# Two attentions in four-row-group tiles: 32 rows a head, dense projections, scores over four banks, new step orders

## The chip, the cores and the metric

One Trainium2 chip, eight cores. Each core takes two of the sixteen sequences and holds all the weights; the cores do not talk to each other. The time is device microseconds of the slowest core. A core has TensorE (PE; its weight loads are PEld), VectorE (DVE), ScalarE (ACT), GpSimd (POOL) and SyncE (SP), which issues DMAs. Each engine runs its own queue in order and waits on semaphores. PSUM has 8 banks of 128 x 512 fp32 values; PE writes there, DVE and ACT read there.

## The reference

Every sequence has 512 tokens of 256 features. Six blocks follow one another, each added to x (the letters are those of the kernel's steps):

```python
x = x + 0.5 * L0_ffn(layernorm(x))   # A: coupling network, three cycles
x = x + L0_attn(layernorm(x))        # B
x = x + 0.5 * L0_ffn(layernorm(x))   # C
x = x + 0.5 * L1_ffn(layernorm(x))   # D
x = x + L1_attn(layernorm(x))        # E, then E2: up and down product
x = x + 0.5 * L1_ffn(layernorm(x))   # F
```

The two attentions, cut to what matters:

```python
# B: 16 heads of 16 content and 32 rotary features, causal
kv_c = x @ W_kv; kv_c = kv_c * rsqrt(mean(kv_c ** 2) + EPS) * g_kv; q_c = x @ W_q
k = concat([heads(kv_c @ W_kdec), rope(heads(x @ W_krope))])
q = concat([heads(q_c @ W_qdec), rope(heads(q_c @ W_qrope))])
out = softmax(causal(q @ k.T / sqrt(48))) @ heads(kv_c @ W_vdec)
# rope(x) = x * cos + concat([-x2, x1]) * sin
# E: 16 heads of 16 features, each head with its own stride over the keys
STRIDES = [1, 1, 2, 2, 2, 2, 4, 4, 4, 4, 8, 8, 8, 8, 16, 16]
out[h] = softmax(q[h] @ k[h, ::stride].T / 4) @ v[h, ::stride]
```

## The kernel before

The work of a core is cut into some 700 named steps such as `0:exp.B.1.2` (sequence 0, step exp, block B, group 1, round 2). Four strings, `ORDER_PE`, `ORDER_DVE`, `ORDER_ACT` and `ORDER_POOL`, list by hand which steps an engine does in which order; each engine walks its list and semaphores keep the order between engines. The two sequences run staggered, so that the attention of one stands beside the feed-forward of the other.

Attention goes by groups of four heads. A head lies in 64 rows (`HEAD_ROWS`), two heads (a pair) in a tile of 128 rows and 512 tokens. In block B the rows of a head are 32 rotary ones, 16 of content, one that carries the softmax shift, and padding; values are kept as a high and a low part in fp32r, for three products (high-high, low-high, high-low). In block E the rows hold content twice, and one product does for all three.

- `turn` (block B, per group and per k or q, two pairs each): PE projects (`rope`, `keys_of`; keys by 32-column matmuls of `w_krope` and `w_kdec`, queries by `w_query`, 128 columns). DVE multiplies by sine (L998) and cosine (L999) and shuffles rows (L1001, `rotate`). POOL adds (L1434), ACT writes the high part (L1267 keys, L1269 queries), POOL subtracts for the low part (L1440).
- `content` (block E): PE projects with 32-column matmuls of `w_qk`, ACT writes a masked high part to `SCRATCH` (L1281), DVE the rest to `QK` (L1012).
- `max` (`maxima`, three rounds a group in B): PE computes coarse scores, with two banks per pair; in B the causal mask is added as a product of bf16 tiles (`mask_twice`, `ident_twice`). DVE takes row maxima (L1029 E, L1035 B). `shift`: PE transposes the maxima, DVE writes them into the queries' tile (L1045).
- `exp` (`exponents`): PE computes scores, two banks per pair, and ACT takes the exponential into `PR` (L1315, two buffers); in B POOL clears the masked triangle (L1449). `sum` multiplies by the values, `divide` transposes and normalizes.

Pairs of banks 0-1 and 2-3 are taken in turn for scores, bank 4 is for sums, and banks 5 to 7 are taken in turn by everything else:

```python
pairs_of_banks, single_banks, held = [0, 2], [5, 6, 7], []
```

So a round of four heads takes both pairs, each with its own signal when full and when read. Every matmul of the kernel but the transposes is on line 568 (`mm`), the transposes are on 581 and 595.

## Time and profile before

| | |
|---|---|
| median of 3 runs | 649.86 us (649.68 to 649.96) |
| span of the profiled execution, slowest core (2) | 648.3 us |
| spans of the 8 cores | 642.0 to 648.3 us |
| busy: PE, DVE, ACT, POOL | 512.6, 350.4, 289.6, 168.9 us |
| chain of waits: PE, DVE, ACT, POOL, issue | 53%, 21%, 13%, 6%, 5% |
| DMA | 10.76 MB; 0.90 busy in the first 27 us, 0.30 in the next 27, near 0 after |

Busy time says how long an engine works, the chain which of it stands on the way to the end; a group's line tells what one operation costs in this kernel. On PE a fp32 matmul leaves two records (two passes), an fp32r or bf16 one leaves one.

### The profile page before, as it was taken

To read this page: it belongs to the slowest core of one execution; us is meant where nothing else is said; L and a number is where in the kernel's file an instruction comes from. 1 tells how busy PE (TensorE), PEld (TensorE's weight loads), DVE (VectorE), ACT (ScalarE), POOL (GpSimd) and SP (SyncE) were. 2 spreads that over 40 slices of the span, in tenths; PEclk is the share of its full clock that TensorE was granted. 3 is DMA by queue.
4 is the path that set the end of the run, shared out by engine and by line. 5 is a ranking of instruction groups with operands and counts; after the bars stand their busy time and mean duration, and the time that the engine had idled before them with its cause. 6 is when DMAs were issued, how large, how long until landed. Compare 5 with 4: busy or idle time off the path is not lost.

```text
span 648.3 us, 8841 instructions; the slowest of 8 cores (642.0 to 648.3 us)
## 1 busy us (share of the span) xinstructions
PE 512.6 (79%) x3276; PEld 325.2 (50%) x3276; DVE 350.4 (54%) x795; ACT 289.6 (45%) x519; POOL 168.9 (26%) x169
## 2 busy tenths in 40 slices
PE   3897848867869859887886789886789999968954
PEld 2674326434545336463553536643434677436842
DVE  5216494646732775646364833458644544675245
ACT  2555125544225314493667244465654241673204
POOL 3600291241432841604213130001100040116020
PEclk9989778985959959999699799899699989988976
DMA  8910000000000000000000000000000000000000
GB/s 216 286 64 1 0 1 1 2 0 1 1 0 2 1 1 1 1 1 0 2 2 2 0 2 1 1 1 1 2 1 1 1 1 0 2 1 17 1 16 33
DMA packets 7226, 10.76 MB, mean 17 GB/s; under 512 B 976, under 2 KB 5648, under 8 KB 7184
## 3 DMA queue, kind: packets, MB, share of 16 engines
q1 hardware_dynamic: 7184, 10.20, 5.5%
q8 instruction: 27, 0.44, 0.3%
q14 instruction: 15, 0.12, 0.1%
HBM read 9.15 MB, written 1.05 MB: 16 GB/s over the span
## 4 chain that ended last, share of the span: by engine, by line
PE 53%; DVE 21%; ACT 13%; POOL 6%; issue 5%; DMA 1%; SPq 0%; DVEq 0%; POOLq 0%; ACTq 0%
PE ps L568 47%; ACT PR L1315 4%; PE ps L595 3%; DVE MX L1035 3%; POOL SCRATCH L1434 3%; PE ps L581 3%; DVE SCRATCH L1001 2%; DVE SCRATCH L998 2%; DVE other L1080 2%; ACT other L1340 2%; POOL QK L1440 2%; DVE XN L953 2%; DVE stats L945 1%; DVE SCRATCH L999 1%; ACT L1315 1%
## 5 line engine op out<-in xcount | busy, mean ns | idle before, releaser
L568 PE MATMUL ps<-QK 64*128 64x256 f32 (+5 forms) x692 | 96.6, 385 | 36.8 <-DVE MX L1035 15.4
L1397 POOL TENSOR_TENSOR rstd<-var,neg_half 128x2 f32<-128x2 f32 (+1 forms) x34 | 25.9, 762 | 289.5 <-DVE var L938 272.6
L568 PEld LDWEIGHTS ps<-QK 64*128 64x128 f32 x692 | 61.0, 207 | 72.8 <-issue 49.9
L1315 ACT ACTIVATE PR<-ps 128x1024 f32<-128x1024 f32 (+3 forms) x74 | 65.4, 930 | 48.4 <-PE ps L568 47.7
L1035 DVE TENSOR_REDUCE MX<-ps 128x2 f32<-128x256 f32 (+2 forms) x64 | 49.1, 819 | 61.9 <-PE ps L568 61.9
L568 PE MATMUL ps<-XT,first 128*128 128x256 f32 x192 | 55.9, 449 | 9.5 <-DVE XT L964 7.0
L568 PEld LDWEIGHTS ps<-XT,first 128*128 128x128 f32 x192 | 42.0, 226 | 21.6 <-issue 9.9
L1434 POOL TENSOR_TENSOR SCRATCH<-SCRATCH 128x512 f32<-128x512 f32 x32 | 40.4, 1274 | 43.2 <-DVE SCRATCH L1001 43.2
L1449 POOL TENSOR_SCALAR_AFFINE_SELECT PR<-PR 128x512 f32<-128x512 f32 (+1 forms) x24 | 20.1, 836 | 102.1 <-ACT PR L1315 102.1
L568 PE MATMUL ps<-XT,w_qk 128*32 128x512 f32 (+4 forms) x512 | 44.8, 499 | 2.1 <-DVE QK L1012 1.4
L568 PE MATMUL ps<-other,first 128*128 128x256 f32 x144 | 40.4, 401 | 6.1 <-ACT other L1234 3.3
L595 PE MATMUL ps<-ident,XN 128*128 128x128 f32 x112 | 20.3, 315 | 29.7 <-DVE XN L953 29.7
L1440 POOL TENSOR_TENSOR QK<-SCRATCH,QK 128x512 fp32r<-128x512 f32 x32 | 40.5, 1287 | 9.9 <-ACT QK L1269 9.9
L1228 ACT ACTIVATE other<-ps,first 128x256 f32<-128x256 f32 x48 | 20.0, 471 | 41.3 <-PE ps L568 41.3
L1045 DVE SCALAR_TENSOR_TENSOR QK<-ps,QK 128x512 fp32r<-128x512 f32 x32 | 20.6, 686 | 29.7 <-PE ps L581 29.7
L1029 DVE TENSOR_REDUCE MX<-ps 128x2 f32<-128x1024 f32 (+6 forms) x32 | 27.6, 903 | 16.9 <-PE ps L568 16.6
L998 DVE TENSOR_TENSOR SCRATCH<-ps,rope_sin 128x512 f32<-128x512 f32 x32 | 21.7, 680 | 27.0 <-PE ps L568 26.7
L568 PEld LDWEIGHTS ps<-other,first 128*128 128x128 f32 x144 | 25.3, 193 | 18.0 <-ACT other L1234 6.3
L1281 ACT ACTIVATE SCRATCH<-ps,derived,columns 128x512 fp32r<-128x512 f32 (+4 forms) x32 | 20.0, 638 | 31.2 <-PE ps L568 27.4
L1012 DVE SCALAR_TENSOR_TENSOR QK<-ps,columns,SCRATCH 128x512 fp32r<-128x512 f32 (+4 forms) x32 | 18.0, 576 | 29.3 <-ACT SCRATCH L1281 29.3
L1340 ACT ACTIVATE other<-ps,columns 128x256 f32<-128x256 f32 x64 | 30.4, 602 | 7.6 <-PE ps L568 7.6
L595 PEld LDWEIGHTS ps<-ident,XN 128*128 128x128 f32 x112 | 14.2, 159 | 37.6 <-DVE XN L953 36.8
(154 smaller groups left out, 944.5 us busy)
## 6 DMA issues: line engine op xcount, KB each, us to landing
w_qk<-in_W_qk_heads SPq DMA_DIRECT2D x1, 1536.0 KB, 12.7
X<-in_L_attn_x SPq DMA_DIRECT2D x4, 256.0 KB, 6.4
w_up<-in_L_attn_W SPq DMA_DIRECT2D x1, 1024.0 KB, 17.2
w_down<-in_L_attn_W SPq DMA_DIRECT2D x1, 1024.0 KB, 19.5
out<-X SPq DMA_DIRECT2D x4, 256.0 KB, 2.1
rows<-in_rows SPq DMA_DIRECT2D x1, 640.0 KB, 11.3
w_query<-in_W_query_pairs SPq DMA_DIRECT2D x1, 512.0 KB, 7.0
w_krope<-in_L_attn_W_krope SPq DMA_DIRECT2D x1, 512.0 KB, 7.8
```

The lines of the kernel that those rows point to most:

```text
L568: return pe.matmul(dst, lhsT, rhs, start=start, stop=stop, skip_group_check=True)
L595: last = pe.transpose(dst[:, f * HALF + t * P:f * HALF + (t + 1) * P], src[:, t, f * P:(f + 1) * P], ident[:])
L998: dve.tensor_tensor(b, src, rope_sin[:], ALU.mult).then_inc(rope_sines.sem, 1)
L1029: last = dve.tensor_reduce(MX[:, q, t0:t0 + len(parts), at], src[:, :, 0:len(parts) * nk].rearrange("p j (t k) -> p t j k", k=nk), AX_X, A ...
L1035: last = dve.tensor_reduce(MX[:, q, t, at], src[:, :, a:a + nk[pair]], AX_X, ALU.max)
L1045: last = dve.scalar_tensor_tensor(queries, src, -1.0, queries, ALU.mult, ALU.add)
L1315: freed(act.activation(PR[0:m, tile_of((s, q, g, r)), 2 * pair:2 * pair + 2, lo:T], ps[0:m, b:b + 2, 0:T - lo], ACT.Exp, scale=SCALE[s]), ...
L1340: last = act.activation(U[:, q, h, j, :], src, ACT.Relu, scale=c_mw1[:, j:j + 1], bias=c_mb1[:, j:j + 1])
L1397: pool.tensor_tensor(rstd[:, q, own], var[:, q, own], neg_half[:, own], ALU.pow).then_inc(rstd_ready.sem, 1)
L1434: pool.tensor_tensor(a, a, b, ALU.add).then_inc(rope_sum.sem, 1)
L1440: pool.tensor_tensor(lo, a, hi, ALU.subtract).then_inc(lo_ready.sem, 1)
L1449: pool.affine_select(out=p, in_=p, compare_op=ALU.is_ge, fill=0.0, base=0, pattern=[[0, 4], [0, n], [1, P]], channel_multiplier=-1).then_i ...
```

## The change

Heads lie four to a tile in 32 rows (`ROWS`), so a group of four heads is one tile in place of two. Content and rotary features lie in tiles of their own, and content is kept as in block E, twice 16 rows, with the shift in row 16 of the queries' second tile.

- Projections are dense: 128 stationary columns (four heads) in one matmul, for `w_krope`, `w_qrope`, `w_qdec`, `w_kdec` and `w_qk`. The doubled weights are made on the chip by DVE copies from `raw_query` and `raw_qk` (`prepare_rest`, now a step of its own, right after the second mixing of the first block), not loaded doubled.
- `turn` becomes `rope`, one tile per k or q, plus `content` for block B too. POOL's subtraction becomes a step `lo`.
- Scores: 32-row matmuls, four heads one after the other, each in its own bank. B has five products (three rotary, two content) for exponents and two for maxima; E has two and one. A round takes four banks at once with one signal.
- The mask is four steps of 32 rows instead of two of 64. Row maxima read four banks in one instruction (B); ACT's exponential covers four banks (where the heads' sizes are equal). `PR` has three buffers.
- Block E sorts the tokens when `XT` is written, so that strided keys lie together, and unsorts them when `AO` is written.
- Any bank per step: PE's order names it (`1:max.B.3.0@4`); the rule of pairs and singles is gone, and sums have no fixed bank.
- All four orders are new; sequence 1 leads. The first weights are issued by ACT, not by SP.

```diff
 def maxima(s, q, g, m):
-    banks = [pair_bank(), pair_bank()]
-    dst = [take(banks[pair], "max", s, q, g, m, pair, width=2) for pair in (0, 1)]
-    for pair in (0, 1):
-        a, b = products_of((s, q, g), pair)[0]
-        for t, first, nk in rounds:
-            at = first[pair]
-            for n in range(2):
-                last = mm(dst[pair][:, n, at:at + nk[pair]], QK[head_rows(n), a, t * P:(t + 1) * P],
-                          QK[head_rows(n), b, 0:nk[pair]], True, s == "E")
...
-        last.then_inc(full[banks[pair]], 1)
+    b = bank_of("max", s, q, g, m)
+    dst = take(b, "max", s, q, g, m, width=4)
+    parts = coarse_of((s, q, g))
+    for t, first, nk in max_rounds(s, g, T)[m]:
+        for a, k in parts:
+            for j in range(4):
+                at, n = first[j // 2], nk[j // 2]
+                columns = slice(0, n) if s == "B" else kept(4 * g + j, T)
+                last = mm(dst[:, j, at:at + n], QK[head_rows(j), a, t * P:(t + 1) * P],
+                          QK[head_rows(j), k, columns][:, 0:n], (a, k) == parts[0],
+                          s == "E" and (a, k) == parts[-1])
+        if s == "B":
+            for low in range(4):
+                for j in range(4):
+                    last = mm(dst[:, j, first[0] + t * P + low * ROWS:first[0] + t * P + P],
+                              ident_rows[head_rows(j), (3 - low) * ROWS:(3 - low) * ROWS + P],
+                              mask_rows[head_rows(j), 0:P - low * ROWS], False, low == 3)
+    last.then_inc(full[b], 1)
```

```diff
 def products_of(e):
+    content = [(content_tile(e, "q", part), content_tile(e, "k", part)) for part in range(2)]
     if e[0] == "E":
-        return [(split_tile(e, "q", p), split_tile(e, "k", p))]
-    return [(rope_tile(e, "q", p, a), rope_tile(e, "k", p, b)) for a, b in ((0, 0), (1, 0), (0, 1))]
+        return content
+    return [(rope_tile(e, "q", a), rope_tile(e, "k", b)) for a, b in ((0, 0), (1, 0), (0, 1))] + content
...
 def content(s, q, g, w):
-    for f, n, half in [(f, n, half) for f in range(KT) for n in range(2) for half in range(2)]:
-        row = HEAD_ROWS * n + 2 * HD * half
-        last = mm(dst[row:row + 2 * HD, 0:T // step],
-                  w_qk[:, f, "qk".index(w), 4 * g + 2 * p + n, HD * half:HD * half + 2 * HD],
-                  XT[:, q, f, 0:T:step], f == 0, f == KT - 1)
+    product(key, [(w_qk[:, f, "qk".index(w), own], XT[:, q, f, columns]) for f in range(KT)], cols_=n)
```

```diff
 # DVE and ACT, per group and k or q: rotation once, and the split of content
 def rotate(q, g, w):
-    for p in range(2):
-        dve.tensor_tensor(b, src, rope_sin[:], ALU.mult).then_inc(rope_sines.sem, 1)
-        freed(dve.tensor_tensor(a, src, rope_cos[:], ALU.mult), "rope", *e)
-        dve.stream_shuffle(out=b, in_=b, mask=SWAPPED).then_inc(rope_turned.sem, 1)
+    dve.tensor_tensor(b, src, rope_sin[:], ALU.mult).then_inc(rope_sines.sem, 1)
+    freed(dve.tensor_tensor(a, src, rope_cos[:], ALU.mult), "rope", "B", *e)
+    dve.stream_shuffle(out=b, in_=b, mask=SWAPPED).then_inc(rope_turned.sem, 1)
...
 def split(s, q, g, w):
+    if w == "q" and s == "B":
+        last = act.activation(first, src, ACT.Copy)
+    elif w == "q":
+        last = act.activation(first, src, ACT.Identity, bias=c_qkb[:, g:g + 1])
+    else:
+        act.activation(second, src, ACT.Identity, scale=c_high,
+                       bias=c_shift if s == "B" else c_khigh[:, g:g + 1])
+        if s == "B":
+            last = act.activation(hi, src, ACT.Identity, scale=c_low)
...
-                        freed(act.activation(PR[0:m, tile_of((s, q, g, r)), 2 * pair:2 * pair + 2, lo:T],
-                                             ps[0:m, b:b + 2, 0:T - lo], ACT.Exp, scale=SCALE[s]),
+                            last = act.activation(PR[0:m, own, first:first + heads, lo:T],
+                                                  ps[0:m, b + first:b + first + heads, 0:T - lo], ACT.Exp, scale=SCALE[s])
```

PE, the first group's maxima of block B, first round; before (two pairs, `QK` scores and then the mask):

```order
L568 MATMUL ps<-QK 128x512 x2
L568 MATMUL ps<-mask_twice,ident_twice 128x128 x2
L568 MATMUL ps<-mask_twice,ident_twice 128x64 x2
L568 MATMUL ps<-QK 128x512 x2
L568 MATMUL ps<-mask_twice,ident_twice 128x128 x2
L568 MATMUL ps<-mask_twice,ident_twice 128x64 x2
```

and after:

```order
L587 MATMUL ps<-QK 128x512 x8
L587 MATMUL ps<-mask_rows,ident_rows 128x128 x4
L587 MATMUL ps<-mask_rows,ident_rows 128x96 x4
L587 MATMUL ps<-mask_rows,ident_rows 128x64 x4
L587 MATMUL ps<-mask_rows,ident_rows 128x32 x4
```

Twelve matmuls in two signalled halves have become 24 with one signal.

ACT, the stretch of block B's first exponents (`PR<-ps`) beside the other sequence's feed-forward (`other<-ps`); before:

```order
L1315 ACT_TABLE_LOAD
L1315 ACTIVATE PR<-ps 128x1024 x2
L1238 ACT_TABLE_LOAD
L1238 ACTIVATE other<-ps,first 128x256
L1244 ACTIVATE other<-ps,derived 128x256
L1248 ACTIVATE other<-other,gc_h,derived 128x256
L1234 ACTIVATE other<-ps,first 128x256
L1315 ACT_TABLE_LOAD
L1315 ACTIVATE PR<-ps 128x2x384 x2
L1238 ACT_TABLE_LOAD
L1238 ACTIVATE other<-ps,first 128x256
```

and after:

```order
L1326 ACT_TABLE_LOAD
L1326 ACTIVATE PR<-ps 128x2048
L1326 ACTIVATE PR<-ps 128x4x384 x2
L1284 ACTIVATE QK<-ps 128x512
L1289 ACTIVATE QK<-ps,derived 128x512
L1293 ACTIVATE SCRATCH<-ps,derived 128x512
L1273 ACTIVATE QK<-SCRATCH 128x512
L1336 ACTIVATE AO<-ps 128x512
L1326 ACTIVATE PR<-ps 128x2048
```

The exponents of a group follow one another, and feed-forward steps, which need another table, stand elsewhere: the whole of ACT's list has 25 table loads before and 9 after.

DVE, two rotations (`SCRATCH<-ps`) of block B; before:

```order
L998 TENSOR_TENSOR SCRATCH<-ps,rope_sin 128x512
L999 TENSOR_TENSOR SCRATCH<-ps,rope_cos 128x512
L1001 STREAM_SHUFFLE SCRATCH<-SCRATCH 128x512
L998 TENSOR_TENSOR SCRATCH<-ps,rope_sin 128x512
L999 TENSOR_TENSOR SCRATCH<-ps,rope_cos 128x512
L1001 STREAM_SHUFFLE SCRATCH<-SCRATCH 128x512
```

and after:

```order
L990 TENSOR_TENSOR SCRATCH<-ps,rope_sin 128x512
L991 TENSOR_TENSOR SCRATCH<-ps,rope_cos 128x512
L993 STREAM_SHUFFLE SCRATCH<-SCRATCH 128x512
L1006 TENSOR_TENSOR QK<-ps,QK 128x512 x2
L1006 TENSOR_TENSOR QK<-ps,SCRATCH 128x512
```

Three instructions serve four heads where they served two; a content split (L1006) for each tile has come in. POOL's two additions per tile (L1434, L1440) are 64 instructions before and 32 after.

## Rows read from the trace of the kernel before

**Rows 1.** The page: span, busy us of the engines, the chain by engine and line.

```profile
span 648.3 us, 8841 instructions; the slowest of 8 cores (642.0 to 648.3 us)
...
PE 512.6 (79%) x3276; PEld 325.2 (50%) x3276; DVE 350.4 (54%) x795; ACT 289.6 (45%) x519; POOL 168.9 (26%) x169
...
PE 53%; DVE 21%; ACT 13%; POOL 6%; issue 5%; DMA 1%; SPq 0%; DVEq 0%; POOLq 0%; ACTq 0%
PE ps L568 47%; ACT PR L1315 4%; PE ps L595 3%; DVE MX L1035 3%; POOL SCRATCH L1434 3%; PE ps L581 3%; DVE SCRATCH L1001 2%; DVE SCRATCH L998 2%; DVE other L1080 2%; ACT other L1340 2%; POOL QK L1440 2%; DVE XN L953 2%; DVE stats L945 1%; DVE SCRATCH L999 1%; ACT L1315 1%
```

**Rows 2.** Busy us by stretch: start:end, length, PE, PEld, DVE, ACT, POOL, clock, DMA.

```profile
81.00:108.00 27.00, 17.96 (x105) 11.55 (x102) 19.91 (x39) 8.76 (x15) 17.14 (x15) 0.75 0.00 1
...
567.00:594.00 27.00, 18.92 (x79) 12.38 (x80) 18.91 (x46) 13.66 (x27) 7.80 (x9) 0.81 0.03 11
594.00:621.00 27.00, 27.00 (x128) 23.59 (x127) 7.82 (x19) 7.63 (x18) 6.27 (x6) 1.00 0.00 1
```

**Rows 3.** PE's groups by form: shapes xcount | busy us, mean ns | idle before.

```profile
L568 PE MATMUL ps<-XT,w_qk 128*32 128x512 f32 x288 | 35.0, 617 | 1.4 <-DVE QK L1012 1.4
L568 PE MATMUL ps<-XT,w_up 128*128 128x256 f32 x128 | 30.4, 392 | 1.1 <-ACT XT L1207 1.1
L568 PE MATMUL ps<-XT,w_krope 128*32 128x512 f32 x128 | 30.3, 617 | 0.0
...
L568 PE MATMUL ps<-other,w_query 128*128 128x512 f32 x32 | 15.7, 609 | 0.4 <-DVE SCRATCH L999 0.4
...
L568 PE MATMUL ps<-XT,w_qk 128*32 128x32 f32 x32 | 0.9, 245 | 0.0
```

**Rows 4.** PE's timeline: start us, length us, line, operation, xcount.

```profile
157.90 0.69 PE L568 MATMUL ps<-QK 64*128 64x384 f32 x2 [1.03 <-DVE MX L1035]
...
157.90 1.01 PE L568 MATMUL ps<-QK 64*128 64x384 f32 x4 [1.03 <-DVE MX L1035]
...
166.20 0.33 PE L568 MATMUL ps<-QK 64*128 64x128 f32 x2 [0.43 <-ACT PR L1315]
...
166.43 0.36 PE L568 MATMUL ps<-QK 64*128 64x256 f32 x1
...
172.00 0.59 PE L568 MATMUL ps<-XT,w_krope 128*32 128x512 f32 x1
...
172.02 0.59 PE L568 MATMUL ps<-other,w_kdec 128*32 128x512 f32 x1
...
172.43 0.59 PE L568 MATMUL ps<-XT,w_krope 128*32 128x512 f32 x1
```

**Rows 5.** DVE's groups by form.

```profile
L1001 DVE STREAM_SHUFFLE SCRATCH<-SCRATCH 128x512 f32<-128x512 f32 x32 | 23.3, 729 | 0.0
...
L998 DVE TENSOR_TENSOR SCRATCH<-ps,rope_sin 128x512 f32<-128x512 f32 x32 | 21.7, 680 | 27.0 <-PE ps L568 26.7 <-POOL QK L1440 0.3
...
L1035 DVE TENSOR_REDUCE MX<-ps 128x2 f32<-128x1024 f32 x16 | 18.8, 1219 | 23.2 <-PE ps L568 23.2
...
L1012 DVE SCALAR_TENSOR_TENSOR QK<-ps,columns,SCRATCH 128x512 fp32r<-128x512 f32 x18 | 13.5, 750 | 21.4 <-ACT SCRATCH L1281 21.4
...
L1035 DVE TENSOR_REDUCE MX<-ps 128x2 f32<-128x512 f32 x16 | 10.9, 682 | 0.0
```

**Rows 6.** ACT's groups by form; the table load has no operands.

```profile
L1315 ACT ACTIVATE PR<-ps 128x1024 f32<-128x1024 f32 x36 | 35.2, 1022 | 26.4 <-PE ps L568 26.3
...
L1315 ACT ACTIVATE PR<-ps 128x768 f32<-128x768 f32 x32 | 24.8, 811 | 20.8 <-PE ps L568 20.1
...
L1315 ACT ACT_TABLE_LOAD x12 | 15.4, 1283 | 0.2
...
L1281 ACT ACTIVATE SCRATCH<-ps,derived,columns 128x512 fp32r<-128x512 f32 x18 | 14.0, 777 | 26.0 <-PE ps L568 22.3 <-DVE QK L1012 3.8
```

**Rows 7.** POOL's two groups of the rotation.

```profile
L1440 POOL TENSOR_TENSOR QK<-SCRATCH,QK 128x512 fp32r<-128x512 f32 x32 | 40.5, 1287 | 9.9 <-ACT QK L1269 9.9
L1434 POOL TENSOR_TENSOR SCRATCH<-SCRATCH 128x512 f32<-128x512 f32 x32 | 40.4, 1274 | 43.2 <-DVE SCRATCH L1001 43.2
```

More of the change, by code:

```diff
@@ L212, in all_steps, with banks_of @@
     return steps
+def banks_of(order):
+    return {step: int(token.partition("@")[2]) for step, token in zip(all_steps(order), order.split()) if "@" in token}
 def build(nc, ins, out):
@@ L381, in tiles_of_groups @@
                 e = st[1:4]
-                if st[0] in ("turn", "content") and e not in tiles:
+                if st[0] in ("rope", "content") and e not in tiles:
                     n = 8 if e[0] == "B" else 4
@@ L761, in exponents @@
+                    last.then_inc(full[b], 1)
                 def exponents(s, q, g, r):
-                    keys, tiles, _ = attention_shapes(s, T)
+                    tiles = attention_shapes(s, T)[1]
                     if r == 0:
@@ L790, in add_up @@
                         pe.wait_ge(masked.sem, masked.at(q, g, r))
[L791 to L795 removed]
+                    else:
+                        read_out(pe, "exp", s, q, g, r)
+                    read_out(pe, "v", s, q)
+                    b = bank_of("sum", s, q, g, 0)
                     dst = take(b, "sum", s, q, g) if r == 0 else ps[:, b, :]
```

879 lines of the change are left out of this document (442 added, 437 removed).

## Prediction

> **What bounds the kernel now.** I read first the span: the profile is of the slowest core, 648.3 us [rows 1]. The median of the runs is 649.86 us, so some 1.5 us lie outside the span, and the sum below is made on the span. Then the chain of waits: PE holds 53% of it, DVE 21%, ACT 13%, POOL 6%, "issue" 5% [rows 1]. In us that is 344, 136, 84, 39 and 32. No engine is the limit all the way: PE is busy 512.6 us, 79%. Then the busy times by stretch, which tell two kinds of time apart [rows 2]. From 594 to 621 us, in the feed-forward of the last sequence, PE is busy for all of 27.00 us. From 81 to 108 us, where keys and queries are rotated, PE has only 17.96 us, while DVE has 19.91 and POOL 17.14. So there are stretches that a cheaper rotation shortens, and stretches that nothing in this change touches. By line, the chain goes through POOL's additions (SCRATCH L1434 3%, QK L1440 2%) and DVE's multiplications and shuffle (L1001 2%, L998 2%, L999 1%): the rotation holds some 10%, about 62 us [rows 1].
>
> **PE, step by step.** Each price is busy time from the lines by form [rows 3].
> Second attention's projections: 256 matmuls of 32 columns cost 48.4 us (five rows of w_qk, 35.0 to 0.9). After, 32 dense ones: 20 of 512 columns, and 4 each of 256, 128 and 64. The nearest dense row, w_query, gives 15.7 us for 16 matmuls (x32 counts two passes), 0.98 each; w_up gives 30.4 / 64 = 0.475 for 256 columns; for the two shorter I take 0.25 and 0.15. Sum 19.6 + 1.9 + 1.0 + 0.6 = 23: minus 25 us.
> First attention's projections: 30.3 (w_krope, with the keys' content beside it) + 15.7 = 46 us become 40 dense ones at 0.98, 39 us: minus 7.
> Scores: two heads in 64 rows start together, and their pair takes 0.32 us for 384 columns: the timeline has two matmuls of 0.69 us, then four that end at 1.01 [rows 4]. That is 0.83 ns a column for a wave of row groups. If four heads in 32 rows also go as one wave, what counts is the number of waves. First attention, exponents: three products times two pairs are six waves, after it five products in one wave each: 1280 columns a group x 8 groups x 0.83 ns = minus 8.5 us. Its maxima: two waves before and after, 0. Second attention, exponents: 13 waves of 512 columns per sequence become 16 (the split of content costs one more product): plus 2.6. Its maxima: per 128 tokens, pairs of 512 + 256, 256 + 128, 128 + 64 and 64 + 32 columns one after the other become waves as long as the wider pair; 4 x 1440 columns per sequence become 4 x 960: minus 3.2. Together minus 9.
> Mask: 256 matmuls become 512. By columns it is 320 instead of 384 per block of four heads, a small gain; but one block's masks go from pair to pair in 0.13 us for four matmuls (QK starts at 166.20, the next QK at 166.43, less 0.107 for its own 128 columns) [rows 4], some 33 ns each, so starting them counts. 256 more x 33 ns: plus 8. Ends -1 and +8; I take +8, since these rows are of the same operation.
> PE: -25 - 7 - 9 + 8 = minus 33, to 480 us.
>
> **DVE** [rows 5]. Rotation: two multiplications at 0.680 us and a shuffle at 0.729, 32 times, are halved: minus 33. Shift: 16 fewer, of the multiplications' length: minus 11. The second attention's split, 18.4 us in five forms (the widest 13.5), becomes 8 x 0.75 for queries and a like sum of 3.7 for keys: minus 9. New: the first attention's content split, 16 x 0.68: plus 11. Row maxima: the same elements in half the instructions for the first attention; 1024 elements take 1.219 and 512 take 0.682, so 0.145 us is fixed, x 32: minus 5. The prepared weights (four copies, reductions, a memset): plus 6. Sum minus 41, to 309.
> **ACT** [rows 6]. The order of its steps has 25 table loads before and 9 after, at 1.283 each: minus 20.5. Exponents: 768 elements take 0.811 and 1024 take 1.022, so 0.18 is fixed, 30 fewer: minus 5. Rotation's copies: 16 fewer of about 0.68: minus 11. The second split: q 8 x 0.777, k two of each size, 15 instead of 20: minus 5. The first attention's content, three instructions a group and sequence, 24 x 0.777: plus 19. Strided copies: plus 1. Sum minus 22, to 268.
> **POOL** [rows 7]: two groups of 32, 40.4 and 40.5 us, are halved: minus 40, to 128.
> **Loads.** Fewer bytes (raw_qk 512 KB for w_qk's 1536), but the weights are prepared earlier on DVE, between the mixing of the two sequences, and that waits for all loads. DVE's own work there is 6 us; -2 to +6 us, I take +2. The first weights are issued by ACT instead of by SP between the halves of X; SPq holds 0% of the chain [rows 1], under 3 us, and I take none of it. The wider stationary tiles of the last product (32 columns for 17), the third probability buffer and the strided copies that sort the tokens cost PE nothing: its heads already lie in 32-row strips, and what PE streams is the same. The dense stretch at the end is the same for whichever sequence ends last.
>
> **From engines to the span.** What the chain holds of each part decides. The rotation's 62 us are halved: minus 31. PE's saving counts by its share of the chain, 344 / 512.6 = 0.67: minus 22. Table loads stand on the chain with 1% [rows 1] (about 6 us); 16 of 25 go: minus 4, and 2 more for the waits they made longer. Shifts, splits and the fixed times: minus 4. This gives 648.3 - 63 = 585.
> Then the cost. Before, the two pairs of a round had two banks each, so DVE read the first pair while PE wrote the second. Now a round fills four banks and is signalled once. The first read waits for the second half of the round, about 0.7 us (two QK waves and masks of [rows 4]), in 80 rounds (48 in the first attention, 32 in the second), 56 us in all. The other sequence's work can stand in that time, so between nothing and all of it counts. DVE holds 21% and ACT 13% of the chain now; I take a quarter: plus 14 with the hand-over. With the loads' 2: 585 + 14 + 2 = 601; the new orders have fewer alternations between tables and single steps, which I cannot price beyond the loads, and I put 4 us on it. **Forecast 597 us of span, 598.5 us of time.**
>
> **A rule of the Trainium skill.** The row shows two row groups in step at full speed, and for four groups only column groups: four matmuls of w_krope and w_kdec start from 172.00 to 172.02 (the first and the last are shown) and the next four 0.43 us later [rows 4]. "TensorE: Matmul & The Clock Gate", section "Measured speedup vs the span model", gives 3.07 times for four row groups of 32, not 4. By that, a wave would be 1.30 as long, and the sum would be near 613 us; no run here shows it yet.
>
> What hangs on it: a distance of 0.55 us between the quads of 512 columns would be that figure, 0.43 the one taken.
>
> **Rivals.**
> A, the four row groups do not stream together: they go as two pairs, or share a path. After, the waves have (5 + 2) x 1280 x 8 columns in the first attention and 2 x (16 x 512 + 3840) in the second, 95,700 columns x 0.83 = 80 us. At double length that is 80 us more on PE. By 0.67 to 1 on the chain it adds 54 to 80: **650 to 680 us, slower than before**. The 51 us to the time before are used up once a wave takes 1.6 to 1.95 times as long (51 / 80 over 1 to 0.67). Against it: the pairs of rows and the quads of columns both go in step [rows 4].
> B, **four banks make the scores serial.** A round now takes half of PSUM, the next of the same sequence often stands on the same four banks (bank 4 three times running for one group's maxima), and PE can go on with it only when all 2048 elements are read: 1.219 x 2 less 0.145, 2.3 us. If nothing stands between, the whole 56 us counts instead of a quarter: 585 + 56 + 2 = 643, with up to 10 less for the new orders, **633 to 645 us**. For it: DVE's MX L1035 holds 3% of the chain already. Against it: banks and order are written out together, and single matmuls stand between most rounds.
> C, **the rotation was the throttle.** Apart from the first and the last, PE has some 8 us or more idle in each of seven stretches of 27 us (the first from 81, the last from 567), with DVE at 15 to 21 in them [rows 2]. With the rotation halved PE could rise to 25 us in all of them, 7 us times seven in place of the 31 booked: 18 less, 565 us without a cost for the banks and 582 with it and the loads: **565 to 582 us**.
> That the change does less than it says is not open: the counts of instructions per engine are read from the built order.
>
> **Numbers.** Forecast 0.53 (its own range 583 to 618), C 0.20, B 0.18, A 0.07, between 645 and 650 0.02. The range that holds 8 in 10 leaves out A, the upper half of B and the lowest part of C: 568 to 635. Faster by over 0.2% (about what a measurement of this kernel can tell from no change): 0.91; within: 0.02; slower: 0.07.
>
> **What would show it.** PE busy near 480, POOL near 128, DVE near 309, ACT near 268. A quad of QK matmuls of 512 columns that starts within 0.05 us, and the next 0.43 us later; at 0.85 it is rival A. In the chain, POOL SCRATCH and QK together under 3%, and MX no larger than before; MX at 6% or more is rival B. Mask matmuls at 33 ns each. The forecast is wrong if PE's share of busy time falls below 76% or rises over 84% of the span.

## The result, and the profile after

| | before | after |
|---|---|---|
| median of undisturbed runs | 649.77 us (647.47 to 649.96) | 503.3 us (502.2 to 504.2, three runs) |
| ratio, 95% interval | | **0.7749** (0.7730 to 0.7768) |
| profiled execution | 648.3 us (core 2) | 501.4 us (core 1) |
| granted clock, mean | 0.885 | 0.931 |
| PE idle (span less busy) | 135.7 us | 71.6 us |

By its ratio the changed kernel takes 0.7749 x 649.8 = 503.5 us. The forecast of 598.5 us and the whole range from 568 to 635 us lie above that: the direction was right, the size was wrong by 95 us. (Some executions show one die at a lower clock and a longer time, whatever the kernel; they are left out of every ratio here.)

The page of the changed kernel: span, busy times, the tenths of PE and of its clock, the chain, and the group of the score products. They answer to [rows 1].

```profile
span 501.4 us, 8833 instructions; the slowest of 8 cores (493.6 to 501.4 us)
...
PE 429.8 (86%) x3376; PEld 293.3 (58%) x3376; DVE 315.2 (63%) x690; ACT 266.8 (53%) x477; POOL 130.7 (26%) x141
...
PE   0998899879887999799797899968899899998953
...
PEclk9999999869798999899998699999997899999975
...
PE 65%; DVE 18%; ACT 9%; issue 4%; DMA 2%; POOL 1%; SPq 0%; DVEq 0%; ACTq 0%
...
L587 PE MATMUL ps<-QK 32*128 32x512 f32 (+6 forms) x1128 | 75.1, 371 | 16.1 <-DVE MX L1023 7.0
```

DVE, ACT and POOL have nearly the work that was forecast (309, 268 and 128 us were said). PE has not: 480 was said, 429.8 it is, and its share of the span is 86%, over the 84% that I had named as the mark of a wrong forecast. The chain's shares in us are 326, 90, 45 and 5 for PE, DVE, ACT and POOL, against 344, 136, 84 and 39: PE's part is nearly what it was, and what went is the time in which the end waited for one of the others. In the chain by line the row maxima (DVE MX L1023) hold 4% of the span; they held 3% before, and 6% or more was to be the sign of rival B. Ahead of the score products PE waits 16.1 us, 7.0 of it for the row maxima (MX); in the kernel before the same group stood so:

```profile
L568 PE MATMUL ps<-QK 64*128 64x256 f32 (+5 forms) x692 | 96.6, 385 | 36.8 <-DVE MX L1035 15.4
```

Busy time by stretch, which answers to [rows 2]: the rotation of the leading sequence, the stretch behind it, and two stretches of the second half.

```profile
core 1: us, PE busy (x) PEld busy (x) DVE busy (x) ACT busy (x) POOL busy (x), PEclk, DMA share, GB/s
66.00:93.00 27.00, 25.95 (x133) 14.44 (x131) 20.04 (x35) 14.20 (x27) 13.57 (x11) 1.00 0.00 1
93.00:120.00 27.00, 21.75 (x300) 14.91 (x304) 22.04 (x35) 11.73 (x14) 7.49 (x8) 0.75 0.01 2
...
400.00:427.00 27.00, 27.00 (x156) 18.27 (x155) 6.57 (x16) 15.37 (x24) 5.09 (x4) 0.98 0.01 1
427.00:454.00 27.00, 25.79 (x129) 22.38 (x127) 20.29 (x53) 11.76 (x27) 11.64 (x11) 1.00 0.00 1
```

Before, the rotation's stretch had 17.96 us of PE in 27; now the like stretch has 25.95, with DVE just as busy (20.04 against 19.91). DVE's work did not vanish there: PE has something else to do beside it. The stretch behind it still has gaps: 21.75 us of PE in 27, at a granted clock of 0.75.

PE's groups by form, the answer to [rows 3]:

```profile
L587 PE MATMUL ps<-QK 32*128 32x512 f32 x320 | 33.5, 454 | 6.6 <-DVE MX L1023 2.6 <-ACT PR L1326 1.8 <-DVE QK L1006 1.7
L587 PE MATMUL ps<-XT,w_qk 128*128 128x512 f32 x40 | 18.5, 597 | 0.0
L587 PE MATMUL ps<-XT,w_krope 128*128 128x512 f32 x32 | 16.4, 637 | 0.0
...
L587 PE MATMUL ps<-other,w_qdec 128*128 128x512 f32 x16 | 8.6, 618 | 0.0
L587 PE MATMUL ps<-other,w_qrope 128*128 128x512 f32 x16 | 8.5, 613 | 0.6 <-DVE SCRATCH L991 0.6
L587 PE MATMUL ps<-mask_rows,ident_rows 32*128 32x128 bf16 x128 | 8.1, 238 | 0.0
L587 PE MATMUL ps<-other,w_kdec 128*128 128x512 f32 x16 | 8.0, 599 | 0.0
...
L587 PE MATMUL ps<-XT,w_qk 128*128 128x256 f32 x8 | 2.1, 386 | 0.0
L587 PE MATMUL ps<-XT,w_qk 128*128 128x128 f32 x8 | 1.4, 300 | 0.0
```

The second attention's projections take 18.5 + 2.1 + 1.4 and 1.1 more for the shortest, 23 us, as was said; the first attention's take 16.4 + 8.6 + 8.5 + 8.0 = 41.5 (39 was said). And the timeline of PE, for the answer to [rows 4]:

```profile
102.72 0.50 PE L587 MATMUL ps<-QK 32*128 32x512 f32 x4 [1.81 <-DVE MX L1023]
...
102.72 0.74 PE L587 MATMUL ps<-QK 32*128 32x512 f32 x8 [1.81 <-DVE MX L1023]
...
200.06 0.32 PE L587 MATMUL ps<-mask_rows,ident_rows 32*128 32x128 bf16 x14
```

The first four matmuls (four heads, four row groups, 512 columns) end 0.50 us after the start, the next four 0.24 us later. So a wave of four costs 0.24 us, not the 0.43 that I took: 0.83 ns a column was read in a stretch at the lower of the clock's two levels (before, the granted clock is 0.50 from 150 to 159 us), and here it is at the upper one (1.00 from 102.70 to 103.50), with 0.47 ns. Four row groups cost no more than two did: in the kernel before, pairs of 64-row matmuls of 512 columns mostly follow one another at 0.23 to 0.24 us where the clock is up and at 0.43 where it is down. The other reading of [rows 4], the four column groups 0.43 us apart at 172.00 us, was no measure for this: the granted clock is 1.00 there, and what is 0.43 us apart are the passes of fp32 products, which at that level take nearly twice as long as these. And 14 of the 16 masks of a block are under way within 0.14 us (the window ends at 200.20), some 10 ns each; at 125.36 us, below, the 16 take 0.23 us until the next products start, 14 ns each.

### The profile page after: what moved, and what is told of

Same layout as the page of the kernel before. It is cut to its first block, busy times and chain, and to the rows that moved or that the text cites. A ratio compares the mean times of both kernels' runs of the same rounds, so it can differ in the third digit from the quotient of the medians.

```text
span 501.4 us, 8833 instructions; the slowest of 8 cores (493.6 to 501.4 us)
## 1 busy us (share of the span) xinstructions
PE 429.8 (86%) x3376; PEld 293.3 (58%) x3376; DVE 315.2 (63%) x690; ACT 266.8 (53%) x477; POOL 130.7 (26%) x141
## 4 chain that ended last, share of the span: by engine, by line
PE 65%; DVE 18%; ACT 9%; issue 4%; DMA 2%; POOL 1%; SPq 0%; DVEq 0%; ACTq 0%
PE ps L587 58%; DVE MX L1023 4%; PE ps L616 4%; ACT PR L1326 4%; PE ps L602 3%; DVE other L1074 2%; DMA X<-in_L_attn_x 2%; DVE stats L938 1%; POOL rstd L1424 1%; DVE X L1113 1%; ACT other L1356 1%; DVE XN L946 1%; DVE SCRATCH L990 1%; DVE mv L928 1%; ACT other L1259 1%
## 5 line engine op out<-in xcount | busy, mean ns | idle before, releaser
L587 PE MATMUL ps<-QK 32*128 32x512 f32 (+6 forms) x1128 | 75.1, 371 | 16.1 <-DVE MX L1023 7.0
L1326 ACT ACTIVATE PR<-ps 128x1536 f32<-128x1536 f32 (+4 forms) x44 | 63.0, 1453 | 34.0 <-PE ps L587 33.9
L587 PEld LDWEIGHTS ps<-QK 32*128 32x128 f32 (+1 forms) x1128 | 48.6, 202 | 48.5 <-issue 24.1
L1023 DVE TENSOR_REDUCE MX<-ps 128x4 f32<-128x2048 f32 (+3 forms) x32 | 46.8, 1485 | 15.8 <-PE ps L587 15.8
L587 PEld LDWEIGHTS ps<-XT,first 128*128 128x128 f32 x192 | 37.7, 202 | 12.4 <-issue 4.1
L1446 POOL TENSOR_TENSOR SCRATCH<-SCRATCH 128x512 f32<-128x512 f32 x16 | 20.3, 1271 | 45.9 <-DVE SCRATCH L993 45.9
L616 PEld LDWEIGHTS ps<-ident,XN 128*128 128x128 f32 x112 | 15.3, 166 | 29.0 <-DVE XN L946 24.7
L1074 DVE SCALAR_TENSOR_TENSOR other<-other,columns 128x256 f32<-128x256 f32 x56 | 30.7, 548 | 1.7
L587 PE MATMUL ps<-XT,w_up 128*128 128x256 f32 x128 | 29.7, 382 | 0.0
L587 PE MATMUL ps<-w_down,other 128*128 128x256 f32 x128 | 28.3, 379 | 0.0
L587 PEld LDWEIGHTS ps<-XT,w_up 128*128 128x128 f32 x128 | 23.6, 190 | 4.8 <-issue 1.8
L587 PEld LDWEIGHTS ps<-w_down,other 128*128 128x128 f32 x128 | 24.2, 190 | 3.3
```

What stands on the lines that cost most here:

```text
L587: return pe.matmul(dst, lhsT, rhs, start=start, stop=stop, skip_group_check=True)
L616: last = pe.transpose(dst[:, f * HALF + t * P:f * HALF + (t + 1) * P], src[:, t, f * P:(f + 1) * P], ident[:])
L1023: last = dve.tensor_reduce(MX[:, q, t, MAX_ROW::ROWS], ps[:, b:b + 4, first[0]:first[0] + nk[0]], AX_X, ALU.max)
L1074: last = dve.scalar_tensor_tensor(g, u[:, j, :], c_mw2[:, j:j + 1], g, ALU.mult, ALU.add)
L1326: last = act.activation(PR[0:m, own, first:first + heads, lo:T], ps[0:m, b + first:b + first + heads, 0:T - lo], ACT.Exp, scale=SCALE[s])
L1446: pool.tensor_tensor(a, a, b, ALU.add).then_inc(rope_sum.sem, 1)
```

## The experiments

Ratios are to the kernel before, run beside it; times are ratio x 649.8 us.

| run | what it is | ratio (95% interval) | us |
|---|---|---|---|
| old_order | new tiles, old order and banks | 0.9636 (0.9606 to 0.9667) | 626.1 |
| old_then_new | old order, new second half | 0.9216 (0.9201 to 0.9232) | 598.9 |
| new_then_old | new first half, old second half | 0.8364 (0.8340 to 0.8388) | 543.5 |
| (the change) | | 0.7749 (0.7730 to 0.7768) | 503.5 |
| same_banks_in_b | new orders, 8 rounds on their forerunner's banks | 0.8269 (0.8247 to 0.8291) | 537.3 |
| same_banks_again | the same with 12 rounds | 0.8436 (0.8412 to 0.8461) | 548.2 |
| old_order_any_bank | old order, 27 rounds moved | 1.0565 (1.0513 to 1.0617) | 686.5 |
| old_order_alternate | old order, 7 rounds moved | 0.9617 (0.9582 to 0.9651) | 624.9 |
| old_order_exp_by_pairs | old order, two banks a job | 0.9685 (0.9666 to 0.9705) | 629.3 |
| by_columns | the change, 32-column projections | 0.7767 (0.7724 to 0.7810) | 504.7 |
| rot_twice | the change, rotation doubled | 0.8376 (0.8323 to 0.8430) | 544.3 |
| old_order_rot_twice | old order, rotation doubled | 1.0320 (1.0281 to 1.0358) | 670.6 |
| before_rot_half | before, rotation on half the columns, a larger memset | 0.9713 (0.9664 to 0.9762) | 631.2 |
| before_one_table | before, one table load left of 25 | 0.9906 (0.9865 to 0.9947) | 643.7 |
| before_busy | before, waits filled | 0.9994 (0.9976 to 1.0011) | 649.4 |
| after_busy | the change, waits filled | 0.7714 (0.7683 to 0.7746) | 501.3 |
| after_busy_light | the change, half as much | 0.7747 (0.7723 to 0.7770) | 503.4 |

### Tiles or orders

old_order: the four lists of steps are the old ones, spelt in the new steps. The line with the first rounds of maxima on PE, in the change and in this run:

```diff
-1:max.B.3.0@4 0:h2.A.2.1@0 1:content.B.0.k@3 1:rope.B.0.q@0 0:h2.A.2.0@2 1:max.B.3.1@4 0:h3.A.2.0@2 0:h3.A.2.1@3
+0:rope.B.1.k@7 0:content.B.1.k@5 0:rope.B.1.q@6 0:content.B.1.q@7 0:max.B.0.0@0 0:max.B.0.1@0 0:max.B.0.2@0
```

> The changed kernel's tiles and steps, but in the order of the kernel before: each old step is replaced by the new ones at its place, sequence 0 leads again, a round of scores always stands in banks 0 to 3, sums in bank 4, single products in 5 to 7 in turn. Theory 1, the cheaper work does it (fewer and denser products, half the rotation): most of the 147 us stay, 520 to 545 us. Theory 2, the new orders do it, by setting other work behind the waits: the layout alone is worth what my sum gave it, 575 to 600 us, and the orders the other 75 to 100. Stretches at half clock: 80 to 100 us by the first, 130 to 150 by the second.

It takes 626 us, 26 more than the slower of the two theories gave: **the tiles bring 24 us, the orders with their banks 123** (0.9636 - 0.7749 = 0.1887). Its page, with the group of the score products and of the maxima:

```profile
span 623.3 us, 8837 instructions; the slowest of 8 cores (619.1 to 623.3 us)
...
PE 475.2 (76%) x3376; PEld 312.2 (50%) x3376; DVE 315.4 (51%) x690; ACT 287.9 (46%) x493; POOL 129.1 (21%) x141
...
L584 PE MATMUL ps<-QK 32*128 32x512 f32 (+6 forms) x1128 | 80.9, 390 | 51.5 <-DVE MX L1020 25.7
```

PE's busy time is 475.2 us, near the 480 forecast: the cheaper work is there. But PE's idle time, 623.3 - 475.2 = 148.1 us, is 12 more than before, and that ahead of score products rose from 36.8 (15.4 of it released by the row maxima) to 51.5 (25.7). With the same 3376 matmuls the new orders then take 76.5 us of idle time away (148.1 to 71.6) and 45.4 us of busy time (475.2 to 429.8). The mean granted clock is 0.865 in the one and 0.931 in the other; read as a mixture of full and half speed that is 2 x 0.135 x 623 = 168 us at half speed against 2 x 0.069 x 501 = 69, and 99 us less at half speed are up to 50 us less of work for the same matmuls (an estimate, from the two mean clocks). So the orders' gain shows as less idle time, and as a granted clock that stays up where PE waits less.

The two hybrids cut both orders at one point and join them crosswise; nothing else changes.

> The new tiles. Up to the point where the leading sequence is through D and the other through B, steps stand in the old order with the old rule of banks; from there on (E, E2, F of the leading one, C to F of the other) they stand in the new order with its banks. PE's steps in the traces reach that point at 370 us in the old order (of 623) and at 287 us in the new one (of 501). If each half's gain is its own: 370 + (501 - 287) + a seam of a few us, so 580 to 600 us.

> The same cut the other way round: the new order with its banks up to there, the old order with the old rule after. If each half's gain is its own: 287 + (623 - 370) + a seam, so 540 to 560 us, and the first half holds two thirds of what the orders bring. If the halves need one another (a state left by the one that only the other uses): both hybrids lie above 600.

Both lie in the ranges of "each half's gain is its own" (598.9 and 543.5 us). The new first half alone is worth 626.1 - 543.5 = 83 us, the new second half alone 27; together 110 of the 123. Two thirds of the orders' gain lie in the part with the first attention, with its rotation, masks and five products a round.

### The banks

In the old order 11 of the 80 rounds of scores stand directly behind another round, all of them on its banks; in the new one 17 do, and none of them on its forerunner's banks. same_banks changes nothing but twelve numbers in PE's list, for instance (starts of two lines)

```diff
-0:back.A.0@1 1:max.B.2.1@4 1:exp.B.0.1@0 1:exp.B.0.2@4
+0:back.A.0@1 1:max.B.2.1@4 1:exp.B.0.1@4 1:exp.B.0.2@4
```

> The changed kernel with its orders, but 12 of its rounds of scores, which stand directly behind another round in PE's order and take the other four banks, take the same four banks as the round ahead of them. If a round that follows another into the same banks waits some 1.9 us for the reader, as the 11 such rounds of the old order do in its trace, and nothing else gives: up to 12 x 1.9 = 23 us, 515 to 527 us. If the readers of those rounds are late anyway: 503 to 508 us.

> The changed kernel with 8 of the 12 rounds of same_banks given the banks of the round ahead of them, those of the first attention; the 4 of the second attention keep theirs. The single look at same_banks gave some 549 us for 12, 46 over the changed kernel, 3.8 each. If it is a price per round: 503 + 8 x 3.8 = 533 us, between 527 and 540. If few of them carry it, those of the first attention (where both sequences' attentions stand side by side): 540 to 550. If those of the second: 505 to 515.

> The kernel of same_banks once more, in more rounds, since its first look gave no ratio with an interval: 545 to 552 us, if its least disturbed run (548.9 us) was right.

same_banks_again is the kernel of same_banks, and the ratio of the twelve is its. **Twelve bank numbers are worth 45 us in this order**, 3.7 each, and the eight of the first attention alone 34, 4.2 each: near to a price per round, and twice the 1.9 first expected. The timeline of PE shows one of the places, first in the changed kernel, then in same_banks_again:

```profile
125.36 0.32 PE L587 MATMUL ps<-mask_rows,ident_rows 32*128 32x128 bf16 x16
125.59 1.16 PE L587 MATMUL ps<-QK 32*128 32x384 f32 x20
```

```profile
132.92 0.33 PE L583 MATMUL ps<-mask_rows,ident_rows 32*128 32x128 bf16 x16
136.50 1.97 PE L583 MATMUL ps<-QK 32*128 32x384 f32 x20 [3.25 <-DVE MX L1019]
```

With other banks, the next round's products start 0.23 us after the masks of the round before. On the same banks PE waits 3.25 us, from 133.25 us on, until DVE has read all four, and the same 20 matmuls then take 1.97 us instead of 1.16: the granted clock is 1.00 until 136 us and 0.50 from 137 on. Most of the wait is not the reading: DVE has steps of the other sequence in its queue first, starts its reduction (1536 elements here) only at 134.69 us and takes 1.75 us for it. Over the span of same_banks_again idle time rises from 71.6 to 103.7 us (546.3 - 442.6) and busy time from 429.8 to 442.6; its page:

```profile
span 546.3 us, 8825 instructions; the slowest of 8 cores (539.9 to 546.3 us)
...
PE 442.6 (81%) x3376; PEld 299.3 (55%) x3376; DVE 314.9 (58%) x690; ACT 267.7 (49%) x477; POOL 130.9 (24%) x141
```

In the old order other bank numbers do nothing, or harm:

> The new tiles in the old order (627 us); only the rounds that stand directly behind another round are given banks 4 to 7, where those have been read by earlier steps: 7 of 80 (in the run with 27 moved, 685 us, most moved rounds had no round directly ahead). If two rounds in a row into the same banks cost 1.9 us each: 7 x 1.9 = 13 us less, 612 to 618 us. If taking banks 5 to 7 from the single products costs more than that: 627 to 645 us.

> The new tiles in the old order (627 us), but 27 of the 80 rounds of scores stand in banks 4 to 7 in place of 0 to 3, wherever those have been read out by steps that stand earlier; nothing else changes. If the hand-over of four banks is what ate the layout's gain in the old order, this gives a third to a half of it back: 600 to 615 us. If the order of the steps is what counts: 620 to 630 us.

```diff
-0:max.B.1.1@0 0:exp.B.0.1@0
+0:max.B.1.1@0 0:exp.B.0.1@4
```

Seven rounds moved off the banks of the round directly ahead: 624.9 us, between the two ranges, and no difference to old_order that the intervals tell. Its idle time ahead of score products did fall, from 51.5 to 37.7 us, and came back elsewhere: the whole is 149.1 us against 148.1. Twenty-seven moved, 20 of them with no round directly ahead: 686 us, 60 more than old_order and above both ranges. "Nothing else changes" was not quite so: with the rounds, 84 and 126 other steps got another number, nearly all within banks 5 to 7, which single products take in turn. The pages of the two, old_order_alternate first:

```profile
PE 476.6 (76%) x3376; PEld 313.6 (50%) x3376; DVE 314.9 (50%) x690; ACT 288.6 (46%) x493; POOL 129.1 (21%) x141
...
L584 PE MATMUL ps<-QK 32*128 32x512 f32 (+6 forms) x1128 | 81.9, 395 | 37.7 <-DVE MX L1020 16.9
```

```profile
PE 496.7 (73%) x3376; PEld 322.9 (47%) x3376; DVE 316.0 (46%) x690; ACT 288.7 (42%) x493; POOL 129.1 (19%) x141
...
L584 PE MATMUL ps<-QK 32*128 32x512 f32 (+6 forms) x1128 | 83.6, 399 | 52.4 <-DVE MX L1020 13.4
```

A round in banks 4 to 7 takes those of the sums and single products, and these then wait for its reader, who stands where an old list put it. In the run with 27 moved the idle time ahead of the score products is what it was (52.4 us), and all of it rose from 148.1 to 682.7 - 496.7 = 186.0; ahead of the up products (XT,w_up), which need no row maxima, it went from 1.2 to 5.2 us, 4.1 of that released by DVE's reading of the maxima. A bank number is worth something only together with the order for which it was written.

### The hand-over of four banks

```diff
-    dst = take(b, "exp", s, q, g, r, width=heads)
-    for kt, q0, at in exp_rounds(s, g, T)[r][1]:
+    for kt, q0, at, pair in [... for pair in range(heads // 2) ...]:
+        half = take(b + 2 * pair, name, s, q, g, r, width=2)
```

> The new tiles in the old order (627 us), but a round of exponents is given as two jobs of two heads and two banks, each with its own signal, and ACT takes the exponential of each by itself; the rounds of maxima stay at four banks. PE waited 23.6 us ahead of rounds of exponents in that order against 6.4 in the kernel before. If that is the hand-over of four banks at once: the waits fall by some 15 us, PE's waves of two heads cost 10 to 15 us more and ACT's shorter instructions 5: 615 to 627 us. If the waits come from elsewhere, only the cost shows: 630 to 645 us.

> The changed kernel, with a round of exponents given as two jobs of two heads and two banks, each with its own signal. In the old order that cost 3 us in all. PE waits 12 us ahead of these rounds here. If the hand-over counts: 495 to 502 us. If PE's extra waves and ACT's shorter instructions count, PE being the busier engine here (86%): 508 to 520 us.

In the old order 629.3 us against 626.1, between the two ranges: PE's busy time rises from 475.2 to 494.2 us, its idle time falls from 148.1 to 135.1. So 13 us of hand-over are bought with 19 us of products, and the four banks at once are about as good as two and two. For the new order (exp_by_pairs) there is one undisturbed execution, 508.0 us, some 1% over the change, and no interval. In its trace busy time rises by 10 us to 439.8, idle time falls by 5 only. That points to the wave of four as the better one there, as the orders have hidden most of the hand-over already; it is not shown beyond noise.

### The projections, the rotation, the tables

by_columns: `for j in range(4): mm(dst[head_rows(j), 0:cols_], lhsT[:, head_rows(j)], rhs, ...)` in place of one matmul.

> The changed kernel, with every dense projection of rope and content (128 stationary columns) given as four matmuls of 32 columns into the four 32-row strips of the bank, as the kernel before did it for keys and for the second attention. If four column groups go in step, the gain on the projections came from needing one wave for four heads instead of two: the same time, 500 to 507 us, PE's busy time within 5 us of 430. If the number of matmuls is what costs (216 more issues of two passes), 510 to 530 us and 10 us or more on PE.

The same time, and busy times within 0.1 us in most groups (w_krope: 15.3 against 16.4), with four times the matmuls (PE's groups by form, by_columns):

```profile
L587 PE MATMUL ps<-XT,w_qk 128*32 128x512 f32 x160 | 18.6, 595 | 0.0
L587 PE MATMUL ps<-XT,w_krope 128*32 128x512 f32 x128 | 15.3, 594 | 0.0
L587 PE MATMUL ps<-other,w_qdec 128*32 128x512 f32 x64 | 8.6, 607 | 0.0
```

So dense weights bring nothing by themselves. What is left of the change in these products is four heads in one bank instead of two in each of two.

The rotation:

```diff
+    dve.stream_shuffle(out=other[:, q, 1, 1024:1536], in_=rope_sin[:], mask=SWAPPED)
+    dve.tensor_tensor(other[:, q, 0, 512:1024], src, rope_sin[:], ALU.mult)
+    dve.tensor_tensor(other[:, q, 1, 512:1024], src, rope_cos[:], ALU.mult)
     dve.tensor_tensor(b, src, rope_sin[:], ALU.mult).then_inc(rope_sines.sem, 1)
...
+    pool.tensor_tensor(other[:, q, 0, 1024:1536], a, b, ALU.add)
     pool.tensor_tensor(a, a, b, ALU.add).then_inc(rope_sum.sem, 1)
...
```

> The new tiles in the old order (627 us), with the rotation's work doubled again: for each of the 16 rope steps DVE does sine, cosine and shuffle twice, POOL adds and subtracts twice, ACT copies twice (the second results go to places that nothing reads; the outputs are untouched), as many instructions as the kernel before had. My sum booked 31 us for that halving on the chain. Theory of the sum: 627 + 31 = 650 to 660 us. Rival, the rotation stands beside waits that other things set in that order: 627 to 640 us.

> The changed kernel (503 us) with the same doubling of the rotation's work on DVE, POOL and ACT, outputs untouched. If the new orders hide the rotation (its steps stand several steps ahead of the maxima that need them): 503 to 515 us. If the rotation still stands on the chain with half of its former 10%: 525 to 540 us.

> The kernel before, with the rotation done on 256 of the 512 columns only: DVE's products and shuffle, POOL's sum and difference, ACT's high part; the other half of those tiles stays zero, so the outputs are not the reference's. Nothing else changes. It measures the rotation's halving alone. My sum: minus 31, 615 to 622 us (less by the instructions' fixed part). Rival C, the rotation was the throttle: minus 49, 600 us or less. Rival, it hardly counts in the old order: 635 to 648 us.

None of the three lies in a range that was given. Doubled, the rotation costs 44 us in the old order and 41 in the new one: both rivals that called it hidden fall, and the new orders do not hide it. These are more likely upper ends, since the second results stand ahead of the first in each queue, while the kernel before passed its two pairs from engine to engine one behind the other; that was not tried. before_rot_half gives minus 18.6 us, but not all else was equal in it. The other half of the tiles has to be zero, so POOL's memset of `QK` covers the whole of it instead of the first 128 columns, and it costs time ahead of all rotation (the kernel before, then this run):

```profile
23.22 2.66 POOL L1458 MEMSET QK<- 128x3072 f32 x1
26.93 0.73 DVE L953 TENSOR_SCALAR XN<-X,mv,rstd 128x256 f32<-128x256 f32 x2
```

```profile
22.51 10.33 POOL L1458 MEMSET QK<- 128x12288 f32 x1
25.56 7.74 DVE L953 TENSOR_SCALAR XN<-X,mv,rstd 128x256 f32<-128x256 f32 x2
34.58 3.75 PE L568 MATMUL ps<-XT,first 128*128 128x256 f32 x8 [7.16 <-DVE XT L964]
```

The same two DVE instructions take 7.74 us instead of 0.73 while the memset runs, PE waits 7.16 us behind them, and the first sine product starts at 82.3 us instead of 76.0. From there to the end the profiled cores take 628.5 - 82.3 = 546.2 us against 648.3 - 76.0 = 572.3: the rotation on half the columns saved 26 us, not 18.6. It took 2.12 us off each of 32 units (a product on DVE went from 0.680 to 0.420, the shuffle from 0.729 to 0.440, POOL's sum from 1.274 to 0.728; POOL's difference and ACT's copy make up the rest), while the change removes 16 units of 5.3 us: 85 us of engine time against 68, which scales 26 to 33. So the halving is worth some 33 to 44 us, an estimate from these three runs. The chain of rot_twice has the rotation's engines back on it (POOL had 1%, DVE 18%):

```profile
PE 56%; DVE 22%; ACT 8%; POOL 7%; issue 4%; DMA 1%; DVEq 0%; SPq 0%; POOLq 0%; ACTq 0%
```

The tables: `ACT.Gelu` to `ACT.Relu`, `ACT.Tanh` to `ACT.Identity`.

> The kernel before, with Relu in place of Gelu and Identity in place of Tanh, so that ScalarE never changes its table (the outputs are not the reference's; number, shape and order of all instructions stay). It measures all 25 table loads of 1.28 us, 32 us of ACT. My sum booked 6 us for 16 of them on the chain, so 9 for all: 640 to 643 us. Rival, each load stands ahead of a step that PE waits for: 610 to 625 us.

6.1 us (3 to 9 by the interval) for 24 of the 25 loads, one being left, so 4 for the 16 that the change saves, where 6 were booked.

### The clock by itself

keep_busy(n) stands ahead of a step that PE waited for; its products (fillers) go into a bank that was read long ago, and nothing reads them:

```diff
+    pe.wait_ge(free[last_job[b][0]], last_job[b][1])
+    for _ in range(times):
+        mm(ps[:, b, 0:192], mask_twice[:], ident_twice[:])
```

> The kernel before, with idle matmuls (mask times identity, 192 columns, into a bank that was read long ago) ahead of the 64 steps that PE waited over 0.35 us for, some 0.7 of each wait, 73 us in all at full clock; the results are untouched. Theory 3, the granted clock feeds back: the 150 us at half clock shrink to under 60, PE's work in them goes up to twice as fast, 605 to 635 us. Rival, waits are set by the other engines and the clock matters little: what is not covered is added, 650 to 690 us.

> The changed kernel, with idle matmuls of 224 columns ahead of the 34 steps that PE waited over 0.35 us for, some 0.7 of each wait, 31 us in all at full clock; the results are untouched. Theory 3: the 70 us at half clock shrink to under 30 and the time to 485 to 498 us. Rival: 503 to 525 us.

> The changed kernel with idle matmuls of 224 columns ahead of the 29 steps that PE waited over 0.5 us for, some 0.35 of each wait, 15 us in all at full clock; the outputs are untouched. With twice that (after_busy) the ratio was 0.771 against 0.775. If that small gain is the clock less what the fillers push back: as much or a little more here, 497 to 501 us. If it is chance: 502 to 505 us.

The page of before_busy, with the fillers' own group:

```profile
span 646.9 us, 10675 instructions; the slowest of 8 cores (644.1 to 646.9 us)
...
PE 561.9 (87%) x4193; PEld 383.3 (59%) x4193; DVE 351.6 (54%) x795; ACT 289.7 (45%) x519; POOL 168.7 (26%) x169
...
L588 PE MATMUL ps<-ident_twice,mask_twice 128*128 128x192 bf16 x917 | 92.5, 256 | 19.3 <-ACT AO L1347 12.5
```

The granted clock rose as expected: 0.956 to 0.968 on all cores of before_busy, against 0.885 on the profiled core before. PE's own work is 561.9 - 92.5 = 469 us, 43 less than 512.6. And the time is the same, 649.4 us, outside both ranges. What PE gained by the clock it spent waiting, or standing behind a filler: fillers and idle time are 177.5 us together, idle time before was 135.7. In the changed kernel the fuller dose gave 0.7714 against 0.7749, with intervals that overlap (501.3 us, where theory 3 said 485 to 498), and half of it 0.7747; neither is told apart from the change. So theory 3 fails as a lever of its own: the 45 us of busy time among the orders' 123 us came where PE waits less, and the fillers, which raised the clock without that, bought nothing. How much of before_busy's lost gain is fillers in the way and how much the other engines' pace was not told apart.

## Why the prediction was wrong

**The step that failed** is one line: "the new orders have fewer alternations between tables and single steps, which I cannot price beyond the loads, and I put 4 us on it." They are worth 123 us (old_order against the change). The 6 us booked for table loads belong to the orders as well (old_order still has the 16 loads: 493 instructions on ACT against 477), so the sum had 10 us for what measured 123. Everything else in it was about the 24 us of the tiles. I had written down what the orders could give without reading it: [rows 1] has PE idle for 648.3 - 512.6 = 135.7 us with no other engine over 54%, so no engine's work alone set the time; the order in which they waited for one another did too. That idle time, with the clock that falls in it, was the size of the question; the forecast left it standing, less the rotation.

**The tiles**, point by point:
- PE's work: minus 33 said, to 480; in the old order 475.2. That it came so near is in part luck, since two terms err in opposite ways. The masks cost 10 to 14 ns each and not 33: by that the 512 new ones are 5 to 7 us against 8 for the 256 old ones, where plus 8 was booked. And the wave of 0.83 ns a column was a price at the lower clock level; it is 0.47 at the upper one, which by itself would make the saving of 9 us on the scores smaller, yet the group of score products fell from 96.6 to 80.9 us in old_order. Why it fell so far was not followed up.
- "PE's saving counts by its share of the chain, 0.67", beside 31 us for the rotation: old_order shows 37 us less busy time and 12 us more idle time, so the rotation's gain and some of PE's own were eaten.
- The hand-over was booked at 14 us, a quarter of 56. Taking terms of my sum: without the tables' 6 and the orders it gave 648.3 - 57 + 14 + 2 = 607; the measured span is 623.3. With 22 for PE and 4 for shifts and splits as booked, and 33 to 44 for the rotation, the gains are 59 to 70 us, of which 25 are seen: by this estimate the hand-over and all else that the tiles cost come to 34 to 45 us, where 16 were booked. Idle time ahead of score products rose by 15 us in the trace. So in the old order the truth stood between my quarter and rival B's whole, nearer to the whole.
- Rotation 31: just under the 33 to 44 of the runs. Tables 4 and 2: 4 measured. DVE, ACT and POOL: within 6, 1 and 3 us.

**The rivals.** A falls: four row groups go in step, 0.24 us a quad (four matmuls, one in each row group), as pairs did at that clock level. The page "TensorE: Matmul & The Clock Gate", section "Measured speedup vs the span model", of the Trainium skill gives 3.07 times for four row groups of 512 columns. The wave 1.30 times as long that I had made of it is not seen between quads that follow one another in this trace, and the measurement decides. The two distances that I named as the test, 0.43 and 0.55 us, were both prices of the lower level. B's mechanism is real, but in the new order the bank numbers take it away: with twelve rounds on their forerunners' banks the kernel is 45 us slower, and without that PE waits 7.0 us ahead of score products for the row maxima. I had given it 18% and put the bank numbers against it as an argument, but priced them at nothing: that is the other half of the step that failed. C was near in its thought (PE rises to 25.95 us in the rotation's stretch, though to 21.75 in the next), wrong in its cause: most of the idle time went through order and banks, and the rotation's work still costs the time (41 us if doubled).

**The range** was built from the costs of the tiles alone; the lowest case ended at 565. A case "the new orders fill PE's idle time" was missing: 601 less half of the 136 us is 533, before anything that the clock gives back.

The 123 us do not split into a share of the banks and a share of the steps. The 45 us are what twelve bad numbers cost the new order, not what good ones would bring the old one: there seven moved rounds changed nothing. The hybrids place two thirds of the gain before the second attention; which trait of the order of the steps does it (other steps between rounds, rotation ahead of its use, which group goes first) was not tried by itself and stays open.

## What to carry to other kernels

When no engine is busy for more than 80% of the span and the orders are written out by hand, as here, the idle time of the busiest engine, plus what the clock loses in it, is the size of what a new order might bring; price it before pricing any instruction. Two rounds in a row on the same PSUM banks can cost the reader's whole turn in its own queue, not only its reading: 3.7 us each in the new order, for one digit in a list; but moving banks under an order that was not made for it brought nothing for 7 rounds and cost 60 us for 27. A price of a matmul read at the lower clock level is nearly twice what it is at the upper one (0.83 and 0.47 ns a column here), so look at the granted clock beside every such row. And an experiment that removes work may add some elsewhere: look at where the first changed step starts.

## What was not expected of the hardware

- PE's granted clock rose from 0.885 to 0.96 with 92.5 us of fillers, and its own work fell by 43 us, with no change of the time (0.9994).
- Four 32-column matmuls and one of 128 columns cost the same to 0.1 us in the groups of w_qk and w_qdec (18.6 and 18.5, 8.6 and 8.6).
- Masks of 32 rows and 32 to 128 columns start 10 ns apart over four row groups (14 in 0.14 us).
- Two DVE instructions took 7.74 us instead of 0.73 while a memset of 10.33 us ran on POOL (before_rot_half).
